# Layer two's expert tiles go through TensorE four at a time

### What is the reference?

```python
g = jnp.einsum('th,ehi->eti', x, w_gate)
u = jnp.einsum('th,ehi->eti', x, w_up)
hmid = jax.nn.silu(g) * u
routed = jnp.einsum('eti,te,eih->th', hmid, combine, w_down)
return (shared + routed).reshape(b, s, h)
```

### What does the change do?

Two pairs (four tiles) become one round, 12 rounds in all. In round g TensorE turns the four tiles of g, turns back those of g-1, multiplies up those of g (not those of an earlier round), and multiplies down those of g-1. ScalarE's order in a round is: copy the two turned pairs of g, gate them, copy two second down weights, weigh the four tiles of g-1, one `row_silu`. Four more buffers for gathered rows lie in `wqkv`. ScalarE takes the second down weights of odd tiles over from VectorE, and `copy_down` waits, as before, until the product that used the buffer is done.

```diff
+        wqkv_free = wqkv_sb[:, :, :].rearrange("p k n -> p (k n)")
+        xg1 = [xg[:, n, :] for n in range(4)] + [wqkv_free[:, n * D:(n + 1) * D] for n in range(4)]
...
-            run_steps(NT1 // 2, NT1 // 2, stages)
+            for g in range(NT1 // 4 + max(lag for lag, _ in stages)):
+                for lag, work in stages:
+                    if 0 <= g - lag < NT1 // 4:
+                        work(g - lag)
...
-                    if t >= 4:
-                        po.wait_ge(s.xgT_done, t - 3)
-                    po.indirect_dma_start(xg[:, t % 4, :], None, xn_dram[s.n],
+                    if s.n == 0:
+                        if t >= 4:
+                            po.wait_ge(s.xgT_done, t - 3)
+                        to, full = xg[:, t % 4, :], s.xg_full[t % 4]
+                    else:
+                        if t == 4:
+                            po.wait_ge(s.wide_done, NTT)
+                        if t >= 8:
+                            po.wait_ge(s.xgT_done, t - 7)
+                        to, full = xg1[t % 8], s.xg_full[t // 2 % 4]
+                    po.indirect_dma_start(to, None, xn_dram[s.n],
                                           bass.IndirectOffsetOnAxis(ap=gidx[:, t:t + 1], axis=0))\
-                      .then_inc(s.xg_full[t % 4], 16)
+                      .then_inc(full, 16)
...
+                def copy_down(p):
+                    t = 2 * p + 1
+                    if p == 0:
+                        ac.wait_ge(s_w1, 256)
+                        ac.wait_ge(s.lists, 2)
+                        ac.wait_ge(s_wo, BATCH)
+                    if p == 1:
+                        ac.wait_ge(s.xT_done, NTT)
+                    if p % 2 == 0:
+                        ac.load(second_owner, texi[0:1, HALF_ROWS + t - 1:HALF_ROWS + t + 3])
+                    if p >= 2:
+                        ac.wait_ge(s.y_done, t - 3)
+                    e = ac.snap(second_owner[t % 4], min_val=0, max_val=s.E - 1)
+                    ac.activation(dn_second[t % 4], dn1_sb[:, bass.ds(e * D, D)], ACT.Copy).then_inc(s.dn_copied_act, 1)
...
-                    run_double_tiles([(0, 1, turn_two), (0, 1, last_wide), (1, 1, gate_two), (2, 1, weigh_two), (3, 3, row_silu)])
+                    def turn_four(g):
+                        turn_two(2 * g)
+                        if g == 0:
+                            last_wide(0, 0)
+                        turn_two(2 * g + 1)
+
+                    def gate_four(g):
+                        gate_two(2 * g)
+                        gate_two(2 * g + 1)
+
+                    def copy_four(g):
+                        copy_down(2 * g)
+                        copy_down(2 * g + 1)
+
+                    def weigh_four(g):
+                        weigh_two(2 * g)
+                        weigh_two(2 * g + 1)
+
+                    def silu_rows(g):
+                        if g < NTT:
+                            row_silu(g, 0)
+
+                    run_double_tiles([(0, turn_four), (0, gate_four), (0, copy_four), (1, weigh_four), (2, silu_rows)])
...
+                    pe.wait_ge(s.xg_full[p % 4], (p // 4 + 1) * 32)
                     for c in range(2):
                         t = 2 * p + c
-                        pe.wait_ge(s.xg_full[t % 4], (t // 4 + 1) * 16)
                         for k in range(KD):
-                            mm = pe.transpose(ps[:, p % 2, c * D + k * P:c * D + (k + 1) * P], xg[:, t % 4, k * P:(k + 1) * P], ident)
+                            mm = pe.transpose(ps[:, p % 2, c * D + k * P:c * D + (k + 1) * P], xg1[t % 8][:, k * P:(k + 1) * P], ident)
                         mm.then_inc(s.xgT_done, 1)
...
-                        pe.wait_ge(s.dn_copied, t + 1)
+                        pe.wait_ge((s.dn_copied, s.dn_copied_act)[c], p + 1)
...
-                    run_double_tiles([(0, 1, turn_two), (0, 1, begin), (2, 1, turn_h_two), (0, 2, experts_of_four), (1, 1, up_two), (1, 1, weights),
-                                      (2, 1, down_two)])
+                    def turn_four(g):
+                        turn_two(2 * g)
+                        if g == 0:
+                            begin(0, 0)
+                        turn_two(2 * g + 1)
+
+                    def turn_h_four(g):
+                        turn_h_two(2 * g)
+                        turn_h_two(2 * g + 1)
+
+                    def up_four(g):
+                        up_two(2 * g)
+                        up_two(2 * g + 1)
+                        if g == 0:
+                            weights(0, 0)
+
+                    def down_four(g):
+                        down_two(2 * g)
+                        down_two(2 * g + 1)
+
+                    run_double_tiles([(0, experts_of_four), (0, turn_four), (1, turn_h_four), (0, up_four), (1, down_four)])
...
-                def copy_down(p, j):
-                    for t in (2 * p, 2 * p + 1):
-                        if t >= 4:
-                            ve.wait_ge(s.y_done, t - 3)
-                        e = ve.snap(second[t // 4 % 2][t % 4], min_val=0, max_val=s.E - 1)
-                        ve.tensor_copy(dn_second[t % 4], dn1_sb[:, bass.ds(e * D, D)]).then_inc(s.dn_copied, 1)
-
-                def turned_two(p, j):
+                def copy_down(p):
+                    t = 2 * p
+                    if p >= 2:
+                        ve.wait_ge(s.y_done, t - 3)
+                    e = ve.snap(second[p // 2 % 2][t % 4], min_val=0, max_val=s.E - 1)
+                    ve.tensor_copy(dn_second[t % 4], dn1_sb[:, bass.ds(e * D, D)]).then_inc(s.dn_copied, 1)
...
-                    run_double_tiles([(0, 1, copy_gate_up), (0, 1, weights(s)), (2, 1, turned_two), (1, 1, gate_two), (1, 1, copy_down),
-                                      (1, 3, row_bias(0)), (1, 3, row_bias(1)), (2, 3, row_bias(2)),
-                                      (4, 3, row_shift), (5, 3, row_gain)])
+                    def turned_four(g):
+                        turned_two(2 * g)
+                        turned_two(2 * g + 1)
+
+                    def first_copies(g):
+                        if g == 0:
+                            copy_gate_up(0)
+                            copy_gate_up(1)
+                            weights(s)(0, 0)
+
+                    def gate_four(g):
+                        gate_two(2 * g)
+                        if 2 * g + 2 < NT1 // 2:
+                            copy_gate_up(2 * g + 2)
+                        gate_two(2 * g + 1)
+                        if 2 * g + 3 < NT1 // 2:
+                            copy_gate_up(2 * g + 3)
+
+                    def copy_four(g):
+                        if g == 0:
+                            weights(s)(2, 0)
+                        copy_down(2 * g)
+                        copy_down(2 * g + 1)
+
+                    def biases(g):
+                        if g < NTT:
+                            for w in range(3):
+                                row_bias(w)(g, 0)
+
+                    def products(g):
+                        if g < NTT:
+                            row_shift(g, 0)
+                            row_gain(g, 0)
+
+                    run_double_tiles([(0, first_copies), (1, turned_four), (0, gate_four), (0, copy_four), (1, biases), (3, products)])
```

More of the change, by code:

```diff
@@ L303, in __init__ @@
                     self.dn_copied = sem("second_down_copied")
+                    self.dn_copied_act = sem("second_down_copied_act")
                     self.hT_done = sem("hidden_turned")
@@ L618, in _ @@
         def _(ac):
+            second_owner = [ac.alloc_register(f"second_owner{j}") for j in range(4)]
             ac.wait_ge(s_dve, 1)
@@ L693, in turn, with turn_two @@
                       .then_inc(s.xgT_ready, 1)
-                def turn_two(p, j):
+                def turn_two(p):
                     ac.wait_ge(s.xgT_done, 2 * p + 2)
@@ L705, in gate, with gate_two @@
                       .then_inc(s.sig_ready, 1)
-                def gate_two(p, j):
+                def gate_two(p):
                     ac.wait_ge(s.gu_done, 2 * p + 2)
@@ L712, in gate_two, with weigh_two @@
                       .then_inc(s.sig_ready, 1)
-                def weigh_two(p, j):
+                def copy_down(p):
[12 more added lines that the diff above has]
+                    ac.activation(dn_second[t % 4], dn1_sb[:, bass.ds(e * D, D)], ACT.Copy).then_inc(s.dn_copied_act, 1)
+                def weigh_two(p):
                     for t in (2 * p, 2 * p + 1):
@@ L1032, in experts, with experts_of_four @@
                     pe.load(now, texi[0:1, g * 4:g * 4 + 4])
-                def experts_of_four(g, j):
+                def experts_of_four(g):
                     pe.load((now, before)[g % 2], texi[0:1, g * 4:g * 4 + 4])
@@ L1040, in expert, with turn_two, up_two @@
                     return pe.snap((now, before)[t // 4 % 2][t % 4], min_val=0, max_val=s.E - 1)
-                def turn_two(p, j):
+                def turn_two(p):
```

(22 more changed lines are left out.)

### What did one profiled run look like?

The page is one execution under the profiler, slowest core; times in us unless marked ns, Lnnn a source line. Parts: engine busy times, 40 slices in busy tenths (PEclk is TensorE's granted clock), DMA queues, the critical chain, the costliest instruction groups (busy, mean ns, idle before and its releaser), DMA issues.

```text
span 459.3 us, 10073 instructions
## 1 busy us (share of the span) xinstructions
PE 420.1 (91%) x3213; PEld 320.4 (70%) x3213; DVE 332.9 (72%) x1159; ACT 229.1 (50%) x572; POOL 215.1 (47%) x208
## 2 busy tenths in 40 slices
PE   8899999899999999888989899899999899969696
PEld 4747899798999997555666675476666564545485
DVE  5886799978866667678899988555666664434685
ACT  3373233434433435887989725444554457224421
POOL 2132688767643320687870100666565622757400
PEclk9999999999999999799899999999999999999999
DMA  8946988788899992388775670135445432323202
GB/s 248 406 157 234 323 279 271 228 277 282 284 297 298 306 307 68 77 226 197 147 174 159 242 270 1 59 115 160 149 141 155 148 115 83 107 74 99 74 24 69
DMA packets 42275, 84.18 MB, mean 183 GB/s; under 512 B 7136, under 2 KB 27104, under 8 KB 41584
## 3 DMA queue, kind: packets, MB, share of 16 engines
q1 hardware_dynamic: 30656, 60.99, 39.4%
q0 software_dynamic: 9936, 20.85, 17.8%
q10 hardware_dynamic: 1632, 1.71, 1.2%
HBM read 65.81 MB, written 15.60 MB: 177 GB/s over the span
## 4 chain that ended last, share of the span: by engine, by line
PE 68%; DVE 15%; issue 5%; ACT 5%; DMA 3%; another core or an unknown queue 2%; POOL 1%; SPq 1%; DVEq 0%; ACTq 0%
PE ps L1112 14%; PE ps L1063 7%; PE ps L1128 7%; PE ps L1290 4%; PE ps L1090 4%; PE ps L1213 4%; PE ps L907 3%; PE ps L1188 3%; PE ps L1301 3%; PE ps L1049 2%; PE ps L891 2%; DMA experts<-in_gu 2%; PE ps L1101 2%; ACT til L778 2%
## 5 line engine op out<-in xcount | busy, mean ns | idle before, releaser
L530 POOL DMA_INDIRECT til<-xn_rows,gidx x95 | 97.0, 1021 | 115.7 <-PE ps L1101 42.8
L1112 PEld LDWEIGHTS ps<-til,experts 128*128 128x128 f32 x752 | 90.6, 192 | 8.1 <-DVE til L1565 3.6
L1112 PE MATMUL ps<-til,experts 128*128 128x128 f32 x752 | 92.2, 276 | 3.1 <-DVE til L1565 1.5
L692 ACT ACTIVATE til<-ps 128x256 f32<-128x256 f32 x47 | 18.0, 383 | 66.1 <-PE ps L1101 63.7
L778 ACT ACTIVATE til<-til,mxs 128x128 f32<-128x128 f32 (+1 forms) x128 | 48.9, 450 | 0.0
L725 ACT ACTIVATE til<-ps,wtile 128x256 f32<-128x256 f32 x95 | 42.2, 470 | 13.1 <-PE ps L1092 13.1
L1128 PE MATMUL ps<-experts,til 128*128 x188 | 48.4, 381 | 0.0
L1657 DVE CUSTOM_DVE_ANT_0 til<-ps,cst 128x128 f32<-128x128 f32 (+1 forms) x128 | 37.9, 353 | 5.0 <-PE ps L1188 2.6
L1063 PE MATMUL ps<-experts,til 128*64 x192 | 36.3, 332 | 1.3 <-issue 1.3
L1065 PE MATMUL ps<-xn,til 128*64 128x192 f32 x192 | 36.3, 332 | 0.0
L1213 PE MATMUL ps<-cst,til 128*128 128x128 f32 x192 | 30.0, 294 | 6.6 <-DVE til L1666 3.0
(11 more groups left out here) (235 smaller groups left out, 927.5 us busy)
## 6 DMA issues: line engine op xcount, KB each, us to landing
experts<-in_gu SPq DMA_DIRECT2D x47, 512.0 KB
sorted_rows<-til SPq DMA_DIRECT2D x95, 128.0 KB
experts<-in_gu SPq DMA_DIRECT2D x8, 768.0 KB
experts<-in_dn SPq DMA_DIRECT2D x4, 1024.0 KB, 11.6
experts<-in_dn SPq DMA_DIRECT2D x8, 384.0 KB
til<-xn_rows,gidx POOLq DMA_INDIRECT x95
experts<-att SPq DMA_DIRECT2D x44, 32.0 KB
xr<-in_x SPq DMA_DIRECT2D x2, 512.0 KB, 4.2
```

The costliest lines, as they stand in the source:

```text
L530: po.indirect_dma_start(xg[:, t % 4, :], None, xn_dram[s.n], bass.IndirectOffsetOnAxis(ap=gidx[:, t:t + 1], axis=0))\
L1112: mm = pe.matmul(ps[:, b0, m * P:(m + 1) * P], gw[:, j, k * w + m * P:k * w + (m + 1) * P], xgT[:, j % 2, k, :], start=(k == 0), stop=(k = ...
```

### How fast was the old version?

| | us |
|---|---|
| time, median of 3 runs (457.42 to 460.2) | 457.54 |
| time of the profiled execution | 461.14 |
| its span in the trace | 459.3 |
| TensorE (PE) busy in the span | 420.1 |
| VectorE (DVE) busy | 332.9 |
| ScalarE (ACT) busy | 229.1 |
| GpSimd (POOL) busy | 215.1 |

### What was expected?

The prediction took layer two's loop to run at TensorE's pace with small gaps. Stalls of +5.8 us less 2.5 us back summed to +3 us on the time before, giving 460.5 us, range 451 to 467.

### Did it help?

Change in run time: +2.7%.

The changed kernel takes 474.37 us (median of 10 runs, 468.16 to 478.11) against 460.18 us (10 runs, 456.94 to 463.56) for the kernel before, run in turn on the same chip. The ratio is 1.0267, with a 95% interval of 1.0209 to 1.0325: slower by about 12 us. The ratio is taken over the fast executions of either kernel, so it is smaller than that of the two medians, and the profiled execution of the changed kernel, at 475.89 us, is one of its slower ones.

What follows compares the result with a forecast made beforehand.

Steps and rivals of the forecast that it cites:

- The direction: Whole kernel: slower, +3 us; chances 0.22 faster by over 1%, 0.45 within 1%, 0.33 slower by over 1%.
- This mechanism: Each round: up products wait for ScalarE's late turned copies, stalling TensorE up to a microsecond; 7.7 or 7.1 us against 7.0.
- +5.8 us for ten such rounds: Layer two's loop: cost of TensorE's stalls over eight rounds with a SiLU and two others, +5.8 us.
- the sum: ScalarE from last down product to turned rows: copy 0.37, weighings 4 x 0.365, SiLU 0.63, turned rows 0.60; about 3.1 us.
- the last term: Loop's ends: 2.5 us back from a last round without up products and gathers that run ahead at the start.
- The rival that was given for the faster side: Each round: copies run under other work, rounds about 6.3 us, kernel near 450; chance 0.22 for faster by over 1%.

### Why was the prediction wrong?

The prediction said 460.5 us, in a range of 451 to 467, against 457.54 before; measured were 474.37 against 460.18, slower by 2.67%. The direction was right, the size was not.

The main cause of the outcome is the order of ScalarE's program. The up products of a round wait for copies of rows turned in the same round, and ScalarE makes these after a down copy that waits for the last down product, four weighings and a SiLU. With only the two turned copies moved ahead of these, the ratio to the kernel before fell from 1.0267 to 1.0068, and nine rounds fell from 71.7 to 62.2 us. This mechanism the prediction had, and nearly its size: it said 7.7 us for a round with a SiLU, 7.1 without and 7.0 before; the trace shows 7.78 (from turns at 324.06 to turns at 331.84 us), 7.26 (316.80 to 324.06) and 7.0. It said +5.8 us for ten such rounds, and by the measured rounds it is 8 x 0.78 + 2 x 0.26 = 6.8 us. With only the SiLU moved out of that chain, the gap ahead of the up products fell from 1.77 to 1.24 us, where the sum had 0.6 us for the SiLU.

The step that failed is the last term: 2.5 us that were to come back from a last round without up products and from gathers that run ahead at the start. The sign was wrong. Outside the nine rounds from the third to the eleventh, the loop took 29.3 us (101.0 less 71.7) and in the kernel before about 23 (86.0 less nine rounds of 7.0): some 6 us more, where 2.5 less was set down. Eight buffers let GpSimd issue eight gathers in a row there, and TensorE, which should have been helped by them, crawled: eight turns took 4.5 us in place of 1.09. Behind the crawl the granted clock fell to its lower level. With the turned copies moved ahead, the stretch from the first up product to the third round's turns took 18.1 us, and 12.8 with rows of no more than five gathers besides, so the crawl and its clock cost 5.3 us. Why a row of gathers does this stays open. The kernel before with the eight buffers alone took 1.0163 times the time of the kernel before (1.0065 to 1.026), so this loss needs no grouping.

A smaller part was left out: a stall can cost twice, when the clock falls after it. After a gap of 2.02 us ahead of the up products, those that had started 0.163 us apart started 0.32 us apart, from about 352.4 to 355.0 us, at a granted clock of 0.50. From that round's turns at 347.39 to the turns two rounds on at 364.88 it took 17.49 us, where two usual rounds take 15.56; 0.25 us of the difference is the longer gap. The prediction counted gaps alone. But the clock does not fall after each such gap: behind one of 2.04 us, up to 376.21 us, it stayed at 1.00, so what decides it is not shown. The Trainium skill says of this, on the page "TensorE: Matmul & The Clock Gate", in "Part 1: The HAM clock gate (the "warmup" mystery)", that activity is what releases the throttle, and that an idle engine falls back to half the rate. The trace agrees in so far as the granted clock is 0.82 of full speed over the window with the crawl, and 1.00 in the nine rounds with the turned copies moved ahead, where no gap is over 1.28 us.

The rival that was given for the faster side, copies that run under other work and rounds of 6.3 us, was built by letting ScalarE copy the next round's turned rows first. Its rounds took 6.9 us on average (62.2 / 9), hardly under the 7.0 before. Three of them took 5.98 to 6.20 us, and two pairs of the kernel before without a gap take 6.24 (3.12 us from turns to turns, as from 315.35 to 318.47). So the saving on TensorE's switches, which the change shortens, is at most 0.3 us a round even when ScalarE is out of the way, and later rounds lose more than that to signals that come late: from the sixth on each took 7.2 to 7.3 us.

The two losses, about 9 us from ScalarE's order and about 5 us from the crawl, make more than the 12 us measured. What the grouping itself gives back was not measured apart: the grouped kernel with the turned rows first (1.0068) and the pairs with the same buffers (1.0163) overlap in their intervals.

### What carries over to other kernels?

When stages are regrouped, write down for every engine the order of its program over one round, and find the chain from the last product of one round to the first product of the next: whatever stands there on a helper engine adds to the round, however idle that engine is on average (ScalarE was busy half of the time). Put the copy that the next product needs ahead of the work that nobody waits for.

More buffers also change when transfers start. Look at what the first rounds do with them, and limit how many gathers may follow one another without making them late.

### What did the runs show of the hardware?

A row of eight gathers, one each 1.25 us, slows TensorE where the profile names no wait. In the changed kernel the row ran from 297.62 to 307.34 us and TensorE's turns crawled from 303.74 to 308.24; with the row moved to 305.31 to 315.04 us the crawl began between 310.97 and 312.40; with at most five gathers in a row it was not seen. The row counts from the last pause: in the run with the row moved, eight gathers from 288.45 to 300.83 us, the fourth of which took 3.46 us, brought no crawl. While it crawls TensorE goes on in steps: the starts behind its gaps lie about 1.43 us or half of that apart, as 306.08, 306.81, 307.52 and 308.95 us in the changed kernel and 313.81, 314.53, 315.25 and 316.65 with the row moved, which is not the step of the gathers. What comes in these steps, and what the two engines share, was not found: the transfers used only 0.19 to 0.43 of the DMA engines' time in those windows, and the gaps came between turns of one tile.

TensorE's signals can come well after the ends that the profile gives its products: with the turned copies moved ahead, ScalarE, idle for 3.18 us, was released 0.88 us after the modelled end of all eight turns, and it needed only the first four; VectorE, which waited for down products, and GpSimd, which waited for the turns, started within 0.2 us of it. With the eight buffers alone, in the row of gathers, turns that end at 301.36 us by the profile were copied by an idle ScalarE at 306.77. The Trainium skill, on the page "Perfetto Trace Analysis" in "Summary: the profiler window per engine type", calls the end that is reported for TensorE an estimate and the time until the signal arrives hidden. This case agrees, with that 0.88 us; a round's slack is better read from when the other engine started.
